# One list of 39 expert tiles for all three routing stages of a mixture-of-experts layer

### What is the reference?

```
x = x + tanh(g_xattn) * cross_attention(layernorm(x), ctx)
```

```
x2     = layernorm(x)
probs  = softmax(x2 @ router_w);  top_p, top_e = top_k(probs, 2)
y      = gelu(x2 @ w_in[e] + b_in[e]) @ w_out[e] + b_out[e]      for each pair (token, e)
x      = x + tanh(g_ffn) * sum over the token's two pairs of top_p * y
```

### Which lines change?

One list of 39 tiles takes the place of the two of 31 and 15. Stage 1 fills up what stage 0 left open, as before, and stage 2 fills up what stages 0 and 1 left open (room_left works out where the open tile of each expert stands and how much room is in it). As stage 2's rows can now fall in any tile from 8 on, tile 8 waits for the sends of stages 1 and 2. The routing of stage 2 moves ahead: take_logits(3) and choose(2) stand in front of the first expert tile, ranks(2) in front of the first transpose, count_third and place_pairs(2) in iteration 0, and POOL issues all sends of stage 2 before the first scatter. A block of 14 keep_busy matmuls stands ahead of the transpose of tile 8. The outputs of stage 1's token tiles (u = 4, 5) are loaded behind the last tile's load.

```diff
-GROUP = [0, 0, 1]
-PAIRS = [GT[n] * P * TOPK for n in range(2)]
-NT = [(PAIRS[n] - E) // P + E for n in range(2)]
-JB = NT[0]
-ALL = NT[0] + NT[1]
+PAIRS = TOK * TOPK
+ALL = (PAIRS - E) // P + E
+UPTO = [(SIZE[0] * P * TOPK - E) // P + E, ((SIZE[0] + SIZE[1]) * P * TOPK - E) // P + E, ALL]
-SEGS = 3 * E
+SEGS = 4 * E
-XRING = 14
+XRING = 12
-HOLD = 15
-YC_AT = JB + 9
-COMBINE_AT = JB + 7
+YC_AT = UPTO[0] + 9
+COMBINE_AT = UPTO[0] + 7
-AFTER = {
-    "experts_1": 2, "take": 6, "choose_0": 7, "choose_1": 8,
-    "ranks": 9, "count": 9, "place": 10, "experts": 11, "gates": 22,
-}
+AFTER = {"count": 0, "place": 0, "experts_1": 1, "gates": 16}
...
             def load_slots(j):
                 if j == PACK:
                     rows_sent(1)
-                if j == JB:
                     rows_sent(2)
...
-                if j >= YC_AT:
-                    sp.wait_ge(xT_ps, j - YC_AT + JB + 5)
+                if YC_AT <= j < YC_AT + SIZE[0] // 2:
+                    sp.wait_ge(xT_ps, j - YC_AT + UPTO[0] + 5)
                     load_outputs(j - YC_AT)
                 load_slots(j)
+            outputs_there(1)
+            for u in range(SIZE[0] // 2, GT[0] // 2):
+                load_outputs(u)
             for u in range(GT[0] // 2):
                 store(u)
-            outputs_there(1)
+            outputs_there(2)
...
             send_stage(0)
             send_stage(1)
-            for j in range(HOLD):
-                scatter(j)
-            number_rows(2, 0, 0)
-            number_rows(2, 0, 1)
-            for i in range(TOPK * SIZE[2]):
-                k, t = i // SIZE[2], i % SIZE[2]
-                if k and t % 2 == 0:
-                    number_rows(2, 1, t // 2)
-                send(2, k, t)
-                scatter(HOLD + i)
-            for j in range(HOLD + TOPK * SIZE[2], ALL):
+            send_stage(2)
+            for j in range(ALL):
                 scatter(j)
...
+            def room_left():
+
+                new = seg[:, 2 * E:3 * E]
+                nc.vector.tensor_tensor(lead2[:], starts[:, 2 * E:3 * E], nt[:, E:2 * E], ALU.subtract)
+                link(nc.vector.tensor_tensor(last2[:], ends[:, 2 * E:3 * E], ends[:, E:2 * E], ALU.subtract))
+                link(nc.vector.tensor_tensor(lead2[:], lead2[:], lead[:], ALU.subtract))
+                nc.vector.scalar_tensor_tensor(out=last2[:], in0=new, scalar=0.5, in1=last2[:],
+                                               op0=ALU.is_ge, op1=ALU.mult)
+                link(nc.vector.scalar_tensor_tensor(out=lead2[:], in0=new, scalar=0.5, in1=lead2[:],
+                                                    op0=ALU.is_ge, op1=ALU.mult))
+                nc.vector.tensor_tensor(last2[:], last2[:], ends[:, E:2 * E], ALU.add)
+                link(nc.vector.tensor_tensor(lead2[:], lead2[:], lead[:], ALU.add))
+                nc.vector.tensor_scalar(limit[:, 2 * E:3 * E], last2[:], float(P), None, ALU.mult)
+                link(nc.vector.scalar_tensor_tensor(out=up[:, 1, :], in0=lead2[:], scalar=float(P), in1=tot2[:],
+                                                    op0=ALU.mult, op1=ALU.add))
...
             def count_third():
 
-                ceil_tiles(count(2), 0)
-                nc.vector.tensor_copy(seg[:, 0:E], nt[:, 0:E])
-                link(nc.vector.tensor_copy(nt[:, E:2 * E], nt[:, 0:E]))
-                segments(E)
+                link(nc.vector.tensor_tensor(tot3[:], tot2[:], count(2), ALU.add))
+                ceil_tiles(tot3[:], 0)
+                link(nc.vector.tensor_tensor(seg[:, 3 * E:SEGS], nt[:, 0:E], nt[:, 2 * E:3 * E], ALU.subtract))
+                segments(SEGS)
...
             count_second()
             place_pairs(1)
+            room_left()
+            take_logits(3)
+            choose(2, 0)
+            choose(2, 1)
...
             logits(3)
             keep_busy(pA[:, 3, :], w_hi[0], 16)
+            ranks(2)
...
                 if 1 <= j <= ALL:
                     transpose_h(j - 1)
+                if j + 2 == PACK:
+                    keep_busy(pG[:, 0, :], w_hi[0], 14)
                 if j + 2 < ALL:
                     transpose_x(j + 2)
```

More of the change, by code:

```diff
@@ L52 @@
 SIZE = [t1 - t0 for t0, t1 in STAGES]
-GROUP = [0, 0, 1]
 GT = [12, 4]
-PAIRS = [GT[n] * P * TOPK for n in range(2)]
-NT = [(PAIRS[n] - E) // P + E for n in range(2)]
-JB = NT[0]
-ALL = NT[0] + NT[1]
+PAIRS = TOK * TOPK
+ALL = (PAIRS - E) // P + E
+UPTO = [(SIZE[0] * P * TOPK - E) // P + E, ((SIZE[0] + SIZE[1]) * P * TOPK - E) // P + E, ALL]
 Q = TOPK * HT
-SEGS = 3 * E
+SEGS = 4 * E
 PACK = 8
-WORDS = [-(-NT[n] // PACK) for n in range(2)]
-LIST = WORDS[0] * PACK
-XRING = 14
+WORDS = -(-ALL // PACK)
+LIST = WORDS * PACK
+XRING = 12
 W = D + 1
 XL = 8
-HOLD = 15
 REP = 12
@@ L272, in build @@
         pR = [pM, pS, pG]
-        slots = [nc.dram_tensor(f"slots{n}", [NT[n] * P, W], F32, kind="Internal").ap() for n in range(2)]
-        y_rows = [nc.dram_tensor(f"y_rows{n}", [PAIRS[0] + NT[n] * P, D], F32, kind="Internal").ap()
-                  for n in range(2)]
+        slots = nc.dram_tensor("slots", [ALL * P, W], F32, kind="Internal").ap()
+        y_rows = nc.dram_tensor("y_rows", [PAIRS + ALL * P, D], F32, kind="Internal").ap()
         s_x = [sem(f"s_x{b}") for b in range(BLOCKS)]
@@ L772, in _ @@
                 if b < 2:
-                    act.dma_start(slots[b], a["empty"][0:NT[b] * P, :]).then_inc(s_fill[b], 16)
+                    rows = slice(b * ALL * P // 2, (b + 1) * ALL * P // 2)
+                    act.dma_start(slots[rows, :], a["empty"][rows, :]).then_inc(s_fill[b], 16)
                 invert(b, 0)
@@ L1117, in count_first @@
                 segments(2 * E)
-                nc.vector.tensor_scalar(limit[:], ends[:, 0:2 * E], float(P), None, ALU.mult)
+                nc.vector.tensor_scalar(limit[:, both], ends[:, both], float(P), None, ALU.mult)
                 link(nc.vector.tensor_tensor(lead[:], starts[:, E:2 * E], nt[:, 0:E], ALU.subtract))
-                link(nc.vector.scalar_tensor_tensor(out=up[:], in0=lead[:], scalar=float(P), in1=total[:],
+                link(nc.vector.scalar_tensor_tensor(out=up[:, 0, :], in0=lead[:], scalar=float(P), in1=total[:],
                                                     op0=ALU.mult, op1=ALU.add))
@@ L1184, in experts @@
                                                  ALU.add))
-                    nc.vector.tensor_copy(ex_i[:, at:at + words], word[:, 0:words]).then_inc(ex_ready, 1)
+                    nc.vector.tensor_copy(ex_i[:, n:n + words], word[:, 0:words]).then_inc(ex_ready, 1)
             for b in range(3):
@@ L1286, in _ @@
                     x_low(j + 2)
-                if AFTER["experts_1"] <= j < AFTER["experts_1"] + 4:
-                    experts(1, (j - AFTER["experts_1"],))
-                if j == AFTER["take"]:
-                    take_logits(3)
-                if j == AFTER["choose_0"]:
-                    choose(2, 0)
-                if j == AFTER["choose_1"]:
-                    choose(2, 1)
                 if j == AFTER["count"]:
@@ L1305, in _ @@
                     gates_start(1)
-                if COMBINE_AT <= j:
+                if COMBINE_AT <= j < COMBINE_AT + SIZE[0]:
                     combine((j - COMBINE_AT) // 2, (j - COMBINE_AT) % 2)
-            for at in range(ALL + 2 - COMBINE_AT, GT[0]):
+            for at in range(SIZE[0], GT[0]):
                 combine(at // 2, at % 2)
@@ L1720, in _ @@
                     second(j - 2, expert[j - 2])
-                if j == AFTER["ranks"]:
-                    ranks(2)
 def kernel(**inputs):
```

103 lines of the change are left out of this document (52 added, 51 removed).

### What does the profiler show before the change?

One profiled execution on the slowest core, in us unless ns is written; L12 is line 12 of the kernel. 1 busy time (PEld: TensorE's weight loads), 2 busy tenths in 40 slices (PEclk: granted clock), 3 DMA queues, 4 the chain that ended last, 5 costly groups with the idle time before them and its releaser, 6 DMA issues.

```text
span 264.8 us, 5558 instructions
## 1 busy us (share of the span) xinstructions
PE 235.4 (89%) x1649; PEld 185.3 (70%) x1649; DVE 168.1 (63%) x522; ACT 135.3 (51%) x310; POOL 140.3 (53%) x175
## 2 busy tenths in 40 slices
PE   7798989999999999899568999999999999999900
PEld 4586453565576546734557689999999999999800
DVE  3797958876776659678587146793446333367745
ACT  4338364433935762354442256656666656666420
POOL 3599426147588850037761735444477764445520
PEclk9999999999999999999997999999999999999965
DMA  7910891282334210002225226444453381797365
GB/s 225 347 53 2 309 311 39 82 300 74 88 119 120 85 37 0 2 20 99 102 99 160 99 87 195 122 120 121 123 168 108 108 274 66 255 352 251 136 200 182
DMA packets 25838, 37.35 MB, mean 141 GB/s; under 512 B 3498, under 2 KB 22955, under 8 KB 25715
## 3 DMA queue, kind: packets, MB, share of 16 engines
q1 hardware_dynamic: 21074, 19.91, 24.7%
q0 software_dynamic: 3744, 10.24, 10.7%
q10 hardware_dynamic: 992, 6.84, 7.5%
HBM read 24.64 MB, written 18.39 MB: 163 GB/s over the span
## 4 chain that ended last, share of the span: by engine, by line
PE 60%; issue 11%; DVE 10%; POOL 10%; ACT 4%; DMA 4%; ACTq 0%; POOLq 0%; DVEq 0%
PE pG L1325 12%; PE pA L1325 11%; PE pM L1325 9%; POOL y_rows L604 9%; PE pM L1393 4%; PE pA L1352 3%; PE pA L1431 3%; PE pA L1445 3%; PE pA L1451 2%; PE pA L1654 2%; ACT prob L689 2%; PE pA L1460 2%; PE pA L1686 2%; PE pA L1466 2%; DMA yc<-y_rows 1%
## 5 line engine op out<-in xcount | busy, mean ns | idle before, releaser
L604 POOL DMA_INDIRECT y_rows<-y_sb,dst_i x46 | 46.0, 1001 | 41.3 <-ACT y_sb L844 37.1
L1265 DVE TENSOR_TENSOR hT_lo<-pA,hT_hi 128x256 fp32r<-128x256 f32 x46 | 19.5, 425 | 43.1 <-ACT hT_hi L838 42.9
L925 DVE TENSOR_REDUCE mx<-pM 128x4 f32<-128x308 f32 x64 | 27.6, 473 | 15.5 <-PE pM L1393 14.9
L596 POOL DMA_INDIRECT slots<-z2a,pos_u x16 | 16.0, 1001 | 25.0 <-DVE pos_u L1163 20.5
L831 ACT ACTIVATE h_sb<-pM 128x256 f32<-128x256 f32 x46 | 17.7, 384 | 21.9 <-PE pM L1325 21.4
L1325 PE MATMUL pM<-win_hi,xT_hi 128*128 x92 | 26.2, 285 | 0.0
L1325 PE MATMUL pM<-win_lo,xT_hi 128*128 x92 | 26.1, 283 | 0.0
L1325 PE MATMUL pM<-win_hi,xT_lo 128*128 x92 | 26.0, 283 | 0.0
L844 ACT ACTIVATE y_sb<-pA 128x256 f32<-128x256 f32 x46 | 17.7, 384 | 16.1 <-PE pA L1325 16.1
L1325 PE MATMUL pA<-wout_hi,hT_lo 128*128 x92 | 25.9, 282 | 0.0
L1325 PE MATMUL pA<-wout_lo,hT_hi 128*128 x92 | 25.9, 281 | 0.0
(11 more groups left out here) (271 smaller groups left out, 653.9 us busy)
## 6 DMA issues: line engine op xcount, KB each, us to landing
xg<-slots SPq DMA_DIRECT2D x46, 128.5 KB, 2.3
slots<-in_empty ACTq DMA_DIRECT2D x1, 3983.5 KB, 14.8
x_sb<-in_x SPq DMA_DIRECT2D x4, 512.0 KB, 7.3
stage<-in_w_in SPq DMA_DIRECT2D x8, 256.0 KB, 2.7
stage<-in_w_out SPq DMA_DIRECT2D x8, 256.0 KB, 2.7
slots<-in_empty ACTq DMA_DIRECT2D x1, 1927.5 KB, 8.1
yc<-y_rows SPq DMA_DIRECT2D x6, 256.0 KB, 4.7
out<-x_sb SPq DMA_DIRECT2D x6, 256.0 KB, 2.2
```

The source lines that it names most:

```text
L596: pool.indirect_dma_start(out=slots[GROUP[s]], out_offset=bass.IndirectOffsetOnAxis(ap=pos_u[:, s, q:q + 1], axis=0), in_=z2[int(s > 0)][: ...
L604: pool.indirect_dma_start(out=y_rows[int(j >= JB)], out_offset=bass.IndirectOffsetOnAxis(ap=dst_i[:, j:j + 1], axis=0), in_=y_sb[:, j % YR ...
L925: nc.vector.tensor_reduce(dst[:, 2 * g:2 * g + 2, 2 * h:2 * h + 2], pM[:, g, 0:4 * KV].rearrange("p (r s n) -> p r s n", s=2, n=KV), AX_X, ...
L1265: nc.vector.tensor_tensor(hT_lo[:, j % 2, :], pS[:, 1, 0:D], hT_hi[:, j % 2, :].bitcast(F32), ALU.subtract).then_inc(h_lo, 1)
```

### How fast was the old version?

| | us |
|---|---|
| median of 3 runs | 268.22 |
| lowest and highest of them | 267.24, 268.35 |
| the profiled execution, its time | 266.63 |
| its span | 264.8 |
| PE busy | 235.4 (89%) |
| DVE, ACT, POOL busy | 168.1, 135.3, 140.3 |

### Did it help?

The edit saved 2.5% of the run time.

The changed kernel takes **261.18 us** in the median of 4 runs (260.85 to 262.10), the kernel before 268.29 us beside it (4 runs, 267.24 to 268.73): a ratio of 0.9746 with a 95% interval from 0.9707 to 0.9785. The forecast was 260.7 us, faster. One slip first: from its fifth on, the prediction's row groups have other numbers than the groups shown ahead of it. Its is the group Rows 9, is Rows 5, is Rows 10, is Rows 6, is Rows 7, is Rows 8, is Rows 12 and the earlier trace rows is Rows 11; 1 to 4 stand. From here on the numbers are those of the groups as shown.

What follows compares the result with a forecast made beforehand. TensorE's expert tiles, 2.11 us each, were taken as the bound. Terms of -14.8 - 0.6 + 7.9 = -7.5 us on the 268.2 us median gave 260.7 us, range 258.9 to 264.3.

Steps and rivals of the forecast that it cites:

- Part 1: Expert stage: 46 tiles become 39 at 2.11 us each, with less routing and loading between; 15.4 us gained.
- Part 2: DVE's added work ahead of tile 0 ends at 148.7; 1.1 us of slack covers it, no cost.
- Part 3: Stage 2's routing blocks DVE 4.14 us behind x_low(2); TensorE idles some 2.2 us, its sequence 2.4 us late.
- Part 4: Eight stage 2 sends, then a load, put tile 8's transpose at 172.85 in place of 164.98: 7.9 us late.
- Part 5: Scatters, rings and later output loads are covered; the tail of 20.8 us stays, 0.3 us either way.
- four signs: Forecast wrong if tile 8 comes after 175, clock shows 0.5 behind it, DVE's work delays tile 0, or tail grows.
- Rival (a): TensorE's clock falls while it waits for tile 8, costing up to 1.7 us: 262.4 us; chance 0.24.
- the first stop: TensorE's idle time of some 2.2 us at tile 1's hidden rows; a clock fall there costs nothing.
- (b): Sends or load land late, tile 8 comes 2.6 us later: 263.3 us, 265.0 at most; chance 0.10.
- (c): Filler ahead of tile 8 hides the wait, tile 8 at 170.8: 258.7 us; chance 0.05.
- (d): Clock stays at 1.2 GHz behind the wait, up to 2.11 us more per tile: slower than before; chance 0.05.
- (e): No effect: the tiles weren't the bound and some other engine takes the time; chance 0.04.

Runs made afterwards that it cites:

- list of 46: Changed kernel with a list of 46 tiles, the last seven holding only empty rows: 278.22 us, ratio 1.0394.
- early routing with the wait at tile 9: Changed kernel with count_third and place_pairs(2) ahead of tile 2's x_low, wait moved to tile 9, filler of 8 there: 259.13 and 258.68 us.
- first stop filled: Changed kernel with 13 filler matmuls in place of 4 ahead of the transpose of tile 1's hidden rows: 262.73 us.
- filler of 30: Changed kernel with 30 filler matmuls in place of 14 ahead of tile 8: 261.19 us.

### Why was the prediction right, and where it was off?

The parts are those of the prediction.

**Part 1, seven tiles fewer: right.** 15.4 us forecast, 15.6 by the list of 46; from tile 8 to the last, before and after differ by 15.22 us (79.06 against 63.84). Tiles are 2.13 us apart on the mean of tiles 8 to 38 ((238.85 - 175.01)/30), 2.09 at the end.

**Part 2, work ahead of tile 0: 0.62 us too small.** The slack that counted wasn't the 1.1 us to DVE's own next work. ranks(2) stands on TensorE ahead of tile 0's transpose, so DVE had to be done when TensorE got there, at 149.2, 0.5 us behind the 148.7. The choice for stage 2 is done about 149.6 against 148.7, and TensorE waits 0.66 us for it (ranks(2) at 149.64, above). In the profile of before the clock is at 0.50 from 141 to 144.4, which slows the logits and the filler, and DVE had that time to spare: the filler of four and the logits took 2.04 and 2.68 us there. In after the clock fell at 130 and not at 141: ranks(1) came 0.95 us later than before (140.98 against 140.03), while the same two took 1.17 and 2.02 us, so that DVE was later and TensorE was not. In the second execution of early routing with the wait at tile 9, the clock is again at 0.50 from 141 to 145, and there ranks(2) waits for nothing. Timeline of PE, first the filler and the logits of before, then ranks(2) of that kernel:

```profile
140.95 2.04 PE L1352 MATMUL pA<-win_hi 128*128 128x512 f32 x4
142.79 2.68 PE L1325 MATMUL pG<-rw,z2T 128*128 128x96 f32 x16
```

```profile
148.80 0.19 PE L1523 MATMUL pG<-m,tri 128*128 128x32 f16 x1
```

The same holds for all 12 profiles with the earlier routing: TensorE waits 0.66 to 0.68 us at ranks(2) in the six where the clock stayed at 1.00 from 141 to 146, and shows no wait there in the six where it was at 0.50. So how much slack there is belongs to the execution, and not to the kernel.

**Part 3, the block on DVE: right.** 4.35 us to the end of its last instruction against 4.14; TensorE idle 1.94 against 2.2; the transpose of tile 1's hidden rows 3.05 us later than before (159.38 against 156.33, rows 9), of which 0.72 are tile 0's delay: 2.33 against 2.4. The experts' instructions took 1.20 us, under the bound of 1.3. The prediction priced them at nothing; that held on DVE and was wrong on POOL, where they stretch two sends (Part 4).

**Part 4, sends and tile 8: mechanism right, 2.16 us too small.** Tile 8 came at 175.01 against 172.85. The terms: 0.62 from Part 2; 0.21 the block; 0.90 the sends (10.11 against 9.21), stretched by two-input instructions on DVE; 0.57 from the last send to the load (3.42 against 2.85); less 0.13 for the landing (2.20 against the 2.33 that lead to 172.85). They make 2.17. The sends' term is the step that was mis-sized: it took stage 1's run of sends for stage 2's, and in stage 1 no experts ran on DVE beside them.

**Part 5, what is covered: right.** The first scatter at 170.66, the tail 20.25 us against 20.8, 0.2 more to the good than the 0.3 allowed. The tail is 20.09 to 20.86 us over the profiles of this study, so this is within their spread.

**Sum and rivals.** In the profile: 2.16 later at tile 8, 0.15 more for the tiles, 0.5 less at the tail, so 259.1 of span where 257.3 was forecast. The timed median came within 0.5 us because before's profiled execution was a quick one; the forecast of -7.5 us meets -7.1 timed, but -5.7 in the profiles. So the mechanism was right, but that the number came so close is partly luck. Of the four signs that the prediction set against itself, two came: tile 8 came after 175, if by 0.01 us, and DVE's added work delayed tile 0. The clock behind tile 8 and the tail gave none.

Rival (a) happened in the place where it costs nothing (the first stop), and was made to happen behind tile 8 by the runs without filler and with the first stop filled. (b) was there in part (0.57 of its 2.6 us). (c), (d) and (e) were not.

What stays open: why the clock fell around 130 in some executions, around 141 in others and at both places in five (the code ahead of both is the same but for the halves of the two slot-filling DMAs), and what sets the time from the last send to the load, 2.57 to 4.13 us.

### What carries over to other kernels?

When a list of work gets shorter at the price of a later start, cost the two separately: here 15.6 us won and 9.3 lost, and the second term was the one that could still be worked on. What sets the late start is a chain (DVE, then POOL's sends, then two DMA waits); only what moves the front of that chain, or puts more useful work ahead of the wait, gains. A faster clock or more filler ahead of the wait gained nothing here (262.73 and 261.19 us against 261.18); the 14 matmuls of filler paid for themselves only because without them the clock fell behind the wait (263.01). When indirect DMAs are on that chain, look at what DVE runs beside them.

### What did the runs show of the hardware?

An indirect DMA's issue on POOL that begins while DVE runs an instruction with both inputs in SBUF ended 0.84 us after that instruction, in place of 0.96 us after its own start: 1.13 and 1.67 us in the changed kernel, 1.02 to 1.93 over all profiles. It waits for that one instruction and not for the next. Reductions don't hold it, and neither do instructions with one of two inputs in PSUM (0.96 to 0.97 us). Of TensorE's clock: in one execution a stop of 1.94 us at 158 was followed by 0.50 and one of 1.86 us at 173 was not; with the filler of 30, a stop of 1.95 us at the first place was not followed by a fall either. So the length of a stop alone didn't decide it in these profiles. Seven of them have this first stop (1.83 to 2.13 us). The clock falls behind it in the four where it had been at 1.00 from 135 on, and not in the three where it had been at 0.50 around 142 to 145; why is open.
